# Attention order in one batch: keys ahead of group 3's first tiles, router turned later, the mask row on ScalarE

## The chip, the core and the metric

The kernel runs on one core of a Trainium2 chip. The metric is the device time of one execution in microseconds. It was 862.98 us (median of 3 runs, 857.77 to 863.03).

## The reference, cut to what matters

Eight sequences of 256 rows go through cross-attention with rotated queries and keys, grouped heads, a relative bias and a mask, and then through a mixture of eight experts, of which each row takes two.

```python
x = x + xattn(layernorm(x), ctx, Wq, Wk, Wv, Wo, rel_pos_bias, mask)
#   Q, K = rope(q @ Wq), rope(kv @ Wk)                  16 query heads, 4 key heads of 64
#   scores = Q K^T / 8 + bias[:, |i - j|], where(mask, scores, -1e9), softmax, @ V, @ Wo
x = x + moe(layernorm(x))
#   logits = silu(xt @ rw1 + rb1) @ rw2 + rb2           top 2 of 8, softmax over the two
#   h = silu(xt @ we1[e] + be1[e]);  h @ we2[e] + be2[e], weighted, added to xt
```

## The kernel before

It has two parts. The first does attention and routing, one sequence ("batch") at a time in `body(b, p, c, a)`, written out for b = 0 to 7 on each engine; the second runs the experts over the sorted rows and is not touched by the change.

A batch is a software pipeline of three. `body(b)` weighs the probabilities of batch b with its values; where `a` holds (all but the last) it also projects, rotates and turns queries and keys of batch b + 1; where `c` holds (all but the first) it finishes batch b - 1: output projection, second layernorm, router. Four groups of four heads follow each other. For a group g, `scores` (TensorE, L459) fills three banks S, head 3 using head 0's again, so it waits until VectorE has read head 0's two tiles. `score_tiles` (VectorE, L945) adds bias and mask and takes minima, two tiles a head; `exps` (ScalarE, L710) exponentiates; `turn_p` (TensorE, L470) transposes into the jobs T{g}0 to T{g}3, `pt_out` (ScalarE, L718) copies them out, `weigh_v` (TensorE, L480) multiplies by the values, `normalise_o` (VectorE, L955 and L957) scales the outputs, `turn_o` (TensorE, L493, jobs O0 to O3) transposes them and `heads_out` (ScalarE, L729) copies them out.

For the next batch `transposed_inputs` (L389, jobs XT and CT) is followed by `inputs_out` (ScalarE, L688), `project_q` (L405, Q0 to Q3) and `project_kv` (L415, KV0, KV1), which VectorE rotates (`rotate_q` L906 to L912, `rotate_kv` L922 to L931). ScalarE rounds (`q_high` L692, `k_high` L697), POOL subtracts the rounded part (`q_low` L1340, `k_low` L1346), TensorE turns (`turn`, L426 for QT0 to QT7, L437 for KT0 to KT3), and ScalarE (`qt_out`, L704) or VectorE (`kt_out`, L1034) copies out. For the batch before, VectorE runs `residual`, `spread`, `seed`, three steps `closer` of a reciprocal square root (L1008, L1013) and `normal_rows` (L1019 to L1026). Then TensorE turns the rows (LXT, L515), ScalarE copies them (`xt_out`), TensorE multiplies (`router_hidden`, Z, L526), ScalarE takes the gate (`gate`, L737 and L741), VectorE finishes it (`router_silu`, L1043), and logits (LG, L537) and counts (CNT) follow.

Every one of these jobs on TensorE takes the next of three banks X in turn, in the order of the list `STAGES`. A job waits until the job three places before it in that list has been emptied. So the place in `STAGES` settles whose copy a job waits for: before the change T23 takes the bank of Z, O1 that of KV1. Each engine works its own instructions strictly in the order in which they are written, so `STAGES` and the bodies of TensorE, ScalarE and VectorE have to agree.

POOL adds bias and mask for a whole group (`bias_and_mask`, L1332, two instructions), once the tiles of the group two before are read, and it waits for the mask row of a batch (`negm_b`, semaphore `nm_ready`). VectorE writes that row in `mask_of` (L888), between the last tiles of group 1 and `rotate_kv(0)`. SP's queue loads inputs and weights at the start, the mask's two loads (semaphore `ld_mask`) ninth and tenth.

Of the kernel before, what the change touches and what calls it, by code (L numbers as in the profile page):

```python
# [36 lines left out]
NEG = 1e30  # L37
# [94 lines left out]
def build(nc, t, out):  # L132
    ctx = ExitStack()
    with ctx:
# [73 lines left out]
        with attn:  # L208
# [166 lines left out]
            def _(pe):  # L375
# [198 lines left out]
                def body(b, p, c, a):  # L574
# [38 lines left out]
                    weigh_v(win, b, p, 1, 2)  # L613
                    if a:
                        project_kv(win, b + 1, 1)
                    weigh_v(win, b, p, 1, 3)
# [3 lines left out]
                    turn_p(win, b, 2, 1)  # L620
                    scores(b, 3, rest)
                    turn_o(win, "O1", b, 1)
                    if a:
                        turn(win, b + 1, "QT0")
                    if c:
                        turn_xt(win, b - 1, 1 - p)
                    if a:
                        turn(win, b + 1, "KT0", "QT4")
                    weigh_v(win, b, p, 2, 0)
                    turn_p(win, b, 2, 2)  # L630
                    if c:
                        router_hidden(win, b - 1)
                    if a:
                        turn(win, b + 1, "KT1", "QT1")
                    weigh_v(win, b, p, 2, 1)
                    turn_p(win, b, 2, 3)
                    if a:
                        turn(win, b + 1, "KT2", "QT5")
                    weigh_v(win, b, p, 2, 2)
                    if a:  # L640
                        turn(win, b + 1, "KT3", "QT2")
                    weigh_v(win, b, p, 2, 3)
# [40 lines left out]
            def _(act):  # L683
                def inputs_out(win):
# [70 lines left out]
                act.dma_start(tb[:], shifted).then_inc(ld_tb, 16)  # L755
                pro = Prologue()
# [16 lines left out]
                def body(b, p, c, a):  # L773
# [3 lines left out]
                    if a:  # L777
                        inputs_out(win)
# [26 lines left out]

                    exps(b, 3, range(0, 2))
                    pt_out(win, b, 2, 0)
                    pt_out(win, b, 2, 1)
                    exps(b, 3, range(2, 4))
                    heads_out(win, "O1", 1)  # L810
                    if a:
                        qt_out(win, 0)
                    if c:
                        xt_out(win)
                    exps(b, 3, range(4, 6))
# [3 lines left out]
                    if c:  # L819
                        gate(win, b - 1)  # L820
                    exps(b, 3, range(6, 8))
                    if a:
                        qt_out(win, 1)
                    pt_out(win, b, 2, 3)
                    if a:
# [3 lines left out]
                    if a:  # L829
                        exps(b + 1, 0, range(0, 4))  # L830
                    pt_out(win, b, 3, 0)
# [856 lines left out]
```

## Time and profile before

| | us |
|---|---|
| median of 3 runs | 862.98 (857.77 to 863.03) |
| profiled execution | 866.31 |
| its span, first to last instruction | 864.5 |
| TensorE (PE) busy | 744.3, 86% |
| VectorE (DVE) busy | 528.4, 61% |
| ScalarE (ACT) busy | 398.3, 46% |
| GpSimd (POOL) busy | 330.3, 38% |
| mean granted TensorE clock | 0.917 |

PE is TensorE's matmuls, PEld its weight loads, DVE is VectorE, ACT ScalarE, POOL GpSimd, SP SyncE; L with a number is a line of the kernel. The granted clock is a share of TensorE's full speed, which it holds at one of two levels, 1.0 (2.4 GHz) and 0.5 (1.2 GHz); a mean between them mixes the two. Times in a timeline count from the first instruction. The attention part ends at about 600 us, the experts follow.

### The profile page before, as it was taken

To read this page: it belongs to the slowest core of one execution; us is meant where nothing else is said; L and a number is where in the kernel's file an instruction comes from. 1 tells how busy PE (TensorE), PEld (TensorE's weight loads), DVE (VectorE), ACT (ScalarE), POOL (GpSimd) and SP (SyncE) were. 2 spreads that over 40 slices of the span, in tenths; PEclk is the share of its full clock that TensorE was granted. 3 is DMA by queue.
4 is the path that set the end of the run, shared out by engine and by line. 5 is a ranking of instruction groups with operands and counts; after the bars stand their busy time and mean duration, and the time that the engine had idled before them with its cause. 6 is when DMAs were issued, how large, how long until landed. Compare 5 with 4: busy or idle time off the path is not lost. (4 is left out here: it accounts for less than half of the span.)

```text
span 864.5 us, 15077 instructions
## 1 busy us (share of the span) xinstructions
PE 744.3 (86%) x4914; PEld 651.6 (75%) x4914; DVE 528.4 (61%) x1713; ACT 398.3 (46%) x809; POOL 330.3 (38%) x223
## 2 busy tenths in 40 slices
PE   5677998998989899789799899862698999889994
PEld 2466986886967787777698699751698898789994
DVE  5865467467576566666565653424667766897663
ACT  2445554554642663653465554402446345564331
POOL 1816424354444544534625624121131331323233
PEclk9879699999989899989899989975699999999997
DMA  8999200010010010000000000710226224643331
GB/s 287 344 336 335 61 13 13 2 38 1 13 38 1 13 38 1 13 26 1 13 26 1 13 20 7 256 38 25 74 43 212 56 43 135 177 132 48 49 49 12
DMA packets 54237, 64.93 MB, mean 75 GB/s; under 512 B 4224, under 2 KB 50464, under 8 KB 54048
## 3 DMA queue, kind: packets, MB, share of 16 engines
q1 hardware_dynamic: 36912, 39.93, 15.0%
q0 software_dynamic: 7296, 8.47, 5.7%
q10 hardware_dynamic: 9968, 15.76, 5.2%
q8 instruction: 33, 0.54, 0.3%
q14 instruction: 28, 0.23, 0.1%
HBM read 34.12 MB, written 31.07 MB: 75 GB/s over the span
## 5 line engine op out<-in xcount | busy, mean ns | idle before, releaser
L1332 POOL TENSOR_TENSOR bmask<-tb,negm_b 128x1024 f32<-128x1024 f32 x64 | 149.7, 2367 | 12.0 <-DVE nmin L945 11.8
L480 PEld LDWEIGHTS bank<-V,PT 128*128 128x128 f32 x1024 | 133.7, 203 | 12.8 <-issue 11.6
L1629 POOL DMA_INDIRECT out_y<-eo,tok x40 | 70.6, 1765 | 190.0 <-DVE eo L1582 183.9
L480 PE MATMUL bank<-V,PT 128*128 128x65 f32 x1024 | 138.5, 284 | 1.1 <-ACT PT L718 1.0
L710 ACT ACTIVATE tp<-tp,nmin 128x256 f32<-128x256 f32 x256 | 112.0, 499 | 52.1 <-DVE nmin L945 52.1
L1487 PE MATMUL bank<-W2hl,hh 128*128 128x512 f32 x304 | 111.1, 406 | 12.3 <-DVE hl L1567 12.3
L1547 ACT ACTIVATE h<-bank,b1p 128x256 f32<-128x256 f32 x152 | 71.2, 475 | 102.5 <-PE bank L1476 102.4
L945 DVE CUSTOM_DVE_ANT_0 tp<-bank,bmask 128x256 f32<-128x256 f32 x256 | 93.3, 419 | 31.6 <-PE bank L459 30.0
L718 ACT ACTIVATE PT<-bank 128x512 f32<-128x512 f32 x128 | 72.1, 589 | 63.9 <-PE bank L470 63.9
L1340 POOL TENSOR_TENSOR qhl<-qr,qhl 128x512 fp32r<-128x512 f32 x32 | 40.8, 1275 | 140.6 <-ACT qhl L692 140.6
L459 PE MATMUL bank<-KT,QT 128*128 128x256 f32 x512 | 84.9, 313 | 4.7 <-DVE nmin L945 4.6
L1476 PE MATMUL bank<-xh,W1h 128*128 128x256 f32 x304 | 86.6, 285 | 2.6 <-DVE xl L1559 1.5
L470 PE MATMUL bank<-consts,tp 128*128 128x128 f32 x512 | 76.4, 284 | 12.8 <-DVE kr L931 6.5
L1489 PE MATMUL bank<-W2hl,hl 128*128 128x256 f32 x304 | 86.2, 283 | 0.0
L1476 PE MATMUL bank<-xh,W1l 128*128 128x256 f32 x304 | 86.0, 283 | 0.0
L1476 PE MATMUL bank<-xl,W1h 128*128 128x256 f32 x304 | 86.0, 283 | 0.0
L1362 POOL DMA_INDIRECT xs_dram<-row,slot x32 | 31.4, 982 | 123.6 <-issue 107.6
L1487 PEld LDWEIGHTS bank<-W2hl,hh 128*128 128x128 f32 x304 | 57.9, 190 | 27.2 <-DVE hl L1567 13.9
L459 PEld LDWEIGHTS bank<-KT,QT 128*128 128x128 f32 x512 | 71.4, 206 | 8.8 <-DVE nmin L945 7.2
L470 PEld LDWEIGHTS bank<-consts,tp 128*128 128x128 f32 x512 | 61.9, 149 | 19.0 <-DVE xtT L1043 7.1
L405 PE MATMUL bank<-wq,xnT 128*128 128x512 f32 x128 | 66.2, 645 | 0.5 <-ACT PT L718 0.5
L1476 PEld LDWEIGHTS bank<-xh,W1h 128*128 128x128 f32 x304 | 58.2, 192 | 4.5 <-DVE xl L1559 1.9
(175 smaller groups left out, 1323.4 us busy)
## 6 DMA issues: line engine op xcount, KB each, us to landing
xs_dram<-pad SPq DMA_DIRECT2D x8, 2340.0 KB, 20.6
tb<-in_we ACTq DMA_DIRECT2D x6, 1024.0 KB, 6.3
bmask<-in_we ACTq DMA_DIRECT2D x6, 1024.0 KB, 6.0
xs<-xs_dram SPq DMA_DIRECT2D x20, 260.0 KB, 2.8
tb<-sym_dram ACTq DMA_DIRECT2D x1, 3072.0 KB, 20.7
cb<-in_ctx SPq DMA_DIRECT2D x8, 256.0 KB, 4.1
out_y<-x SPq DMA_DIRECT2D x8, 256.0 KB, 2.1
tb<-in_we SPq DMA_DIRECT2D x2, 1024.0 KB, 9.0
```

Source lines behind the costliest of these rows:

```text
L459: last = pe.matmul(S[i % len(S)][:, qt * N:(qt + 1) * N], QT[:, GROUPS * g + i, qt * P:(qt + 1) * P], KT[:, hl, g, :], start=hl == 0, stop ...
L470: last = pe.transpose(bk[:, j * P:(j + 1) * P], tp[:, g % 2, 4 * hp + j, kc * P:(kc + 1) * P], ident[:])
L480: last = pe.matmul(PV[hp][:, j * (D + 1):(j + 1) * (D + 1)], PT[:, u, j * P:(j + 1) * P], V[:, p, kc, g, :], start=kc == 0 and j == 0, sto ...
L710: act.activation(tp[:, g % 2, j, :], tp[:, g % 2, j, :], ACT.Exp, bias=nmin[:, g % 2, j:j + 1], scale=-1.0).then_inc(ex, 1)
L718: act.activation(PT[:, u, :], bk[:], ACT.Copy).then_inc(done, 1)
L945: dve.tensor_tensor_reduce(out=tp[:, g % 2, j, :], in0=S[i % len(S)][:, qt * N:(qt + 1) * N], in1=bmask[:, g % 2, i, qt, :], scale=1.0, sc ...
L1332: last = pool.tensor_tensor(bmask[:, g % 2, :, qt, :], tb[:, heads, shift:shift + N][:, :, ::-1], negm_b[:, p, :].unsqueeze(1).broadcast_t ...
L1476: last = pe.matmul(HB[k % len(HB)][:, 0:TILE], w[:, p, d, k * P:(k + 1) * P], x[:, d, :], start=n == 0, stop=n == len(products) - 1)
L1487: pe.matmul(EO[s][:], hh[:, k, s * P:(s + 1) * P], W2hl[:, p, k].rearrange("p a n -> p (a n)"), start=k == 0, stop=k == HH - 1, skip_group ...
L1489: last = pe.matmul(EO[s][:, 0:DM], hl[:, k, s * P:(s + 1) * P], W2hl[:, p, k, 0, :], start=False, stop=k == HH - 1, skip_group_check=True)
L1547: act.activation(h[:, k, :], HB[k % len(HB)][:, 0:TILE], ACT.Silu, bias=b1p[:, e % 2, k:k + 1]).then_inc(h_ready, 1)
L1629: pool.indirect_dma_start(out=out_rows, out_offset=bass.IndirectOffsetOnAxis(ap=tok[:, s:s + 1], axis=0), in_=eo[:, s, :], in_offset=None, ...
```

## The change

The edits, all in the attention part:

- `STAGES`: QT0 goes ahead of O1, and LXT and Z go two places back. So T23 takes the bank of KT1, KT2 that of Z, and O1 that of T20.
- TensorE: `project_kv(1)` one `weigh_v` earlier; QT0 ahead of head 3's scores of group 3; KT0, QT4 and T22 ahead of LXT; KT1 ahead of Z; the turned keys one `weigh_v` later at the end.
- ScalarE: the copies and exponentials of group 3 in the matching order, and the next batch's first four exponentials in two halves around the copy of T30.
- `mask_of` moves from VectorE to ScalarE, as an activation of the copy kind with a scale and a bias. At the start it waits for `ld_mask` on ScalarE's queue, after the load of `tb` is issued and ahead of the copy of XT; in a batch it stands ahead of `inputs_out`.
- VectorE: `score_tiles(3, 0..1)` moves behind `closer(1)`, `rotate_kv(1)`, `closer(2)` and `normalise_o(1)`; `kt_out(0)` goes between head 2's and head 3's tiles, and `kt_out(1)` ahead of `router_silu`.

```diff
--- before.py
+++ after.py
@@ -57,7 +57,7 @@
 STAGES = [
     ["XT", "CT", "T00", "T01", "KV0", "O3", "T02", "T03", "Q0"],
     ["Q1", "Y", "T10", "T11", "O0", "Q2", "T12", "T13", "Q3", "KV1"],
-    ["T20", "T21", "O1", "QT0", "LXT", "KT0", "QT4", "T22", "Z", "KT1", "QT1", "T23", "KT2", "QT5", "KT3", "QT2", "QT6"],
+    ["T20", "T21", "QT0", "O1", "KT0", "QT4", "T22", "LXT", "KT1", "Z", "QT1", "T23", "KT2", "QT5", "KT3", "QT2", "QT6"],
     ["T30", "T31", "LG", "QT3", "T32", "O2", "QT7", "T33", "CNT"],
 ]
 ONLY_A = ["XT", "CT", "Q0", "Q1", "KV0", "Q2", "Q3", "KV1",
@@ -610,36 +610,38 @@
                     weigh_v(win, b, p, 1, 1)
                     if a:
                         project_q(win, b + 1, 3)
+                    if a:
+                        project_kv(win, b + 1, 1)
                     weigh_v(win, b, p, 1, 2)
-                    if a:
-                        project_kv(win, b + 1, 1)
                     weigh_v(win, b, p, 1, 3)
 
                     scores(b, 3, first)
                     turn_p(win, b, 2, 0)
                     turn_p(win, b, 2, 1)
+                    if a:
+                        turn(win, b + 1, "QT0")
                     scores(b, 3, rest)
                     turn_o(win, "O1", b, 1)
                     if a:
-                        turn(win, b + 1, "QT0")
+                        turn(win, b + 1, "KT0", "QT4")
+                    turn_p(win, b, 2, 2)
                     if c:
                         turn_xt(win, b - 1, 1 - p)
-                    if a:
-                        turn(win, b + 1, "KT0", "QT4")
                     weigh_v(win, b, p, 2, 0)
-                    turn_p(win, b, 2, 2)
+                    if a:
+                        turn(win, b + 1, "KT1")
                     if c:
                         router_hidden(win, b - 1)
                     if a:
-                        turn(win, b + 1, "KT1", "QT1")
+                        turn(win, b + 1, "QT1")
                     weigh_v(win, b, p, 2, 1)
                     turn_p(win, b, 2, 3)
+                    weigh_v(win, b, p, 2, 2)
                     if a:
                         turn(win, b + 1, "KT2", "QT5")
-                    weigh_v(win, b, p, 2, 2)
+                    weigh_v(win, b, p, 2, 3)
                     if a:
                         turn(win, b + 1, "KT3", "QT2")
-                    weigh_v(win, b, p, 2, 3)
                     if a:
                         turn(win, b + 1, "QT6")
                     if a:
@@ -681,6 +683,10 @@
 
             @block.scalar
             def _(act):
+                def mask_of(nb, p):
+
+                    act.activation(negm_b[:, p, :], mrow8[:, nb * N:(nb + 1) * N], ACT.Copy, bias=NEG, scale=-NEG).then_inc(nm_ready, 1)
+
                 def inputs_out(win):
                     for name, dst in (("XT", xnT), ("CT", cT)):
                         bk, done, came = result(win, name)
@@ -753,6 +759,8 @@
                 act.wait_ge(st_sym, 16)
                 shifted = bass.AP(sym_dram.tensor, 0, [[1, P], [2 * N, H], [1, N + P]])
                 act.dma_start(tb[:], shifted).then_inc(ld_tb, 16)
+                act.wait_ge(ld_mask, 32)
+                mask_of(0, 0)
                 pro = Prologue()
                 inputs_out(pro)
                 for tt in range(TT):
@@ -775,6 +783,7 @@
 
                     exps(b, 1, range(0, 2))
                     if a:
+                        mask_of(b + 1, 1 - p)
                         inputs_out(win)
                     pt_out(win, b, 0, 0)
                     pt_out(win, b, 0, 1)
@@ -803,32 +812,34 @@
                         q_high(win, b + 1, 3)
                         k_high(win, b + 1, 1)
 
+                    pt_out(win, b, 2, 0)
                     exps(b, 3, range(0, 2))
-                    pt_out(win, b, 2, 0)
                     pt_out(win, b, 2, 1)
+                    if a:
+                        qt_out(win, 0)
+                    heads_out(win, "O1", 1)
                     exps(b, 3, range(2, 4))
-                    heads_out(win, "O1", 1)
-                    if a:
-                        qt_out(win, 0)
+                    if a:
+                        qt_out(win, 4)
+                    pt_out(win, b, 2, 2)
                     if c:
                         xt_out(win)
                     exps(b, 3, range(4, 6))
-                    if a:
-                        qt_out(win, 4)
-                    pt_out(win, b, 2, 2)
                     if c:
                         gate(win, b - 1)
-                    exps(b, 3, range(6, 8))
                     if a:
                         qt_out(win, 1)
                     pt_out(win, b, 2, 3)
+                    exps(b, 3, range(6, 8))
                     if a:
                         for k in (5, 2, 6):
                             qt_out(win, k)
 
                     if a:
-                        exps(b + 1, 0, range(0, 4))
+                        exps(b + 1, 0, range(0, 2))
                     pt_out(win, b, 3, 0)
+                    if a:
+                        exps(b + 1, 0, range(2, 4))
                     pt_out(win, b, 3, 1)
                     if a:
                         qt_out(win, 3)
@@ -881,11 +892,6 @@
 
                     s = tensor[:, i:i + 1] if isinstance(i, int) else tensor[:, bass.ds(i, 1)]
                     return s.rearrange("p a d -> p (a d)") if len(s.shape) == 3 else s
-
-                def mask_of(nb, p):
-
-                    m = mrow8[:, nb * N:(nb + 1) * N] if isinstance(nb, int) else mrow8[:, bass.ds(nb * N, N)]
-                    dve.tensor_scalar(negm_b[:, p, :], m, -NEG, NEG, ALU.mult, ALU.add).then_inc(nm_ready, 1)
 
                 def halves_swapped(bk, heads):
                     return bk[:, 0:heads * D].rearrange("p (h a d) -> p h a d", h=heads, a=2)[:, :, ::-1, :]
@@ -1138,7 +1144,6 @@
                 dve.wait_ge(ld_mask, 32)
                 dve.tensor_copy(mcol[:], mu8[:]).then_inc(dstep, 1)
                 dve.wait_ge(dstep, steps.next())
-                mask_of(0, 0)
                 rotate_kv(pro, 0, 0, 0)
                 rotate_q(pro, 0, 2)
                 rotate_q(pro, 0, 3)
@@ -1163,7 +1168,6 @@
                         normalise_o(b - 1, 3)
                     score_tiles(b, 1, rest)
                     if a:
-                        mask_of(b + 1, 1 - p)
                         rotate_kv(win, b + 1, 1 - p, 0)
                         rotate_q(win, b + 1, 0)
 
@@ -1182,7 +1186,6 @@
                         closer(0)
                     if a:
                         rotate_q(win, b + 1, 3)
-                    score_tiles(b, 3, range(0, 2))
                     if c:
                         closer(1)
                     if a:
@@ -1190,16 +1193,20 @@
                     if c:
                         closer(2)
                     normalise_o(b, 1)
+                    score_tiles(b, 3, range(0, 2))
                     if c:
                         normal_rows(b - 1)
-                    score_tiles(b, 3, range(2, 4))
+                    score_tiles(b, 3, range(2, 3))
                     if a:
                         kt_out(win, 0)
+                    score_tiles(b, 3, range(3, 4))
+                    if a:
+                        kt_out(win, 1)
                     if c:
                         router_silu(win, b - 1)
                     if a:
-                        for k in range(1, 4):
-                            kt_out(win, k)
+                        kt_out(win, 2)
+                        kt_out(win, 3)
 
                     normalise_o(b, 2)
                     if a:
```

## Rows read from the trace of the kernel before

**Rows 1.** The page: busy time, share of the span and instructions of each engine.

```profile
PE 744.3 (86%) x4914; PEld 651.6 (75%) x4914; DVE 528.4 (61%) x1713; ACT 398.3 (46%) x809; POOL 330.3 (38%) x223
```

**Rows 2.** Waits: engine, line, for whom: us in total, times, longest.

```profile
PE bank L493 <- DVE ON L957: 24.6, 10, 3.0
...
PE bank L470 <- DVE kr L931: 6.5, 2, 3.3
```

**Rows 3.** Stretches: us, busy time per engine, then granted clock, DMA share, GB/s.

```profile
82.07:107.06 24.99, 24.21 (x161) 23.71 (x161) 10.90 (x34) 15.49 (x33) 14.15 (x8) 0.66 0.37 112
107.06:512.88 405.82, 371.79 (x2487) 319.05 (x2486) 246.13 (x931) 209.74 (x450) 186.02 (x127) 0.94 0.04 14
146.71:173.18 26.47, 24.55 (x191) 23.08 (x191) 13.22 (x58) 17.09 (x37) 11.64 (x7) 0.87 0.04 12
212.91:237.09 24.18, 22.81 (x191) 21.84 (x191) 13.22 (x59) 17.10 (x37) 11.69 (x7) 0.93 0.04 12
213.20:216.60 3.40, 3.40 (x23) 3.09 (x20) 2.79 (x11) 3.40 (x9) 2.85 (x4) 0.50 0.11 37
250.70:254.10 3.40, 3.40 (x7) 1.34 (x5) 0.00 (x0) 0.42 (x2) 0.00 (x0) 0.50 0.00 0
```

**Rows 4.** Timeline of TensorE, b = 2: start, us, what [idle before <- releaser].

```profile
209.17 0.72 PE L459 MATMUL bank<-KT,QT 128*128 128x256 f32 x4
212.91 0.84 PE L493 MATMUL bank<-consts,ON 128*128 128x128 f32 x4 [3.03 <-DVE ON L957]
...
222.17 0.66 PE L470 MATMUL bank<-consts,tp 128*128 128x128 f32 x4 [1.03 <-DVE xtT L1043]
...
226.28 1.66 PE L459 MATMUL bank<-KT,QT 128*128 128x256 f32 x12
```

**Rows 5.** Timeline of VectorE, same batch.

```profile
205.04 0.69 DVE L912 TENSOR_TENSOR qr<-bank,ra 128x512 f32<-128x512 f32 x1
...
209.21 0.35 DVE L1008 SCALAR_TENSOR_TENSOR nw<-nw 128x1 f32<-128x1 f32 x2
...
209.67 0.48 DVE L922 SCALAR_TENSOR_TENSOR ra<-bank,mcol,rope 128x256 f32<-128x256 f32 x1
...
211.12 0.34 DVE L1008 SCALAR_TENSOR_TENSOR nw<-nw 128x1 f32<-128x1 f32 x2
...
212.68 0.15 DVE L1019 SCALAR_TENSOR_TENSOR nw<-mv,nw 128x2 f32<-128x2 f32 x1
...
212.94 0.99 DVE L1026 TENSOR_SCALAR row<-x,nw 128x256 f32<-128x256 f32 x2
```

**Rows 6.** Timeline of POOL, same batch.

```profile
206.47 1.28 POOL L1340 TENSOR_TENSOR qhl<-qr,qhl 128x512 fp32r<-128x512 f32 x1 [3.06 <-ACT qhl L692]
212.04 1.41 POOL L1346 TENSOR_TENSOR kdup<-kr,kdup 128x256 fp32r<-128x256 f32 x2 [4.28 <-ACT kdup L697]
...
215.81 9.34 POOL L1332 TENSOR_TENSOR bmask<-tb,negm_b 128x1024 f32<-128x1024 f32 x4
```

**Rows 7.** One line: ns min/median/max. Then groups by line: us busy, mean ns.

```profile
L888 DVE TENSOR_SCALAR negm_b<-mrow x8: 286/290/5099, 19.4 to 451.2; 128x256 f32<-128x256 uint8 x8
...
L697 ACT ACTIVATE kdup<-kr 128x256 fp32r<-128x256 f32 x32 | 11.5, 408 | 36.0 <-DVE kr L931 36.0
```

**Rows 8.** Timeline of ScalarE, batch b = 2.

```profile
220.49 0.63 ACT L741 ACTIVATE sg<-sg 128x512 f32<-128x512 f32 x1
```

**Rows 9.** Timeline of VectorE, then POOL, batch b = 3.

```profile
242.62 5.10 DVE L888 TENSOR_SCALAR negm_b<-mrow 128x256 f32<-128x256 uint8 x1
...
242.89 4.67 POOL L1332 TENSOR_TENSOR bmask<-tb,negm_b 128x1024 f32<-128x1024 f32 x2
```

**Rows 10.** The start: SP's issue, issue to landing (DMA view), ScalarE's first copy.

```profile
6.51 0.54 SPq L321 DMA_DIRECT2D mrow<-in_mask  x1
...
mrow<-in_mask SPq DMA_DIRECT2D x1, 256.0 KB, 7.0
...
10.31 0.60 ACT L688 ACTIVATE xnT<-bank 128x512 f32<-128x512 f32 x1 [7.10 <-PE bank L389]
```

More of the change, by code:

```diff
@@ L612, in body @@
                         project_q(win, b + 1, 3)
-                    weigh_v(win, b, p, 1, 2)
                     if a:
                         project_kv(win, b + 1, 1)
+                    weigh_v(win, b, p, 1, 2)
                     weigh_v(win, b, p, 1, 3)
@@ L623, in body @@
                     if a:
-                        turn(win, b + 1, "QT0")
+                        turn(win, b + 1, "KT0", "QT4")
+                    turn_p(win, b, 2, 2)
                     if c:
                         turn_xt(win, b - 1, 1 - p)
+                    weigh_v(win, b, p, 2, 0)
                     if a:
-                        turn(win, b + 1, "KT0", "QT4")
-                    weigh_v(win, b, p, 2, 0)
-                    turn_p(win, b, 2, 2)
+                        turn(win, b + 1, "KT1")
                     if c:
@@ L804, in body @@
                         k_high(win, b + 1, 1)
+                    pt_out(win, b, 2, 0)
                     exps(b, 3, range(0, 2))
-                    pt_out(win, b, 2, 0)
                     pt_out(win, b, 2, 1)
-                    exps(b, 3, range(2, 4))
-                    heads_out(win, "O1", 1)
                     if a:
                         qt_out(win, 0)
-                    if c:
-                        xt_out(win)
-                    exps(b, 3, range(4, 6))
+                    heads_out(win, "O1", 1)
+                    exps(b, 3, range(2, 4))
                     if a:
@@ L819, in body @@
                     if c:
+                        xt_out(win)
+                    exps(b, 3, range(4, 6))
+                    if c:
                         gate(win, b - 1)
-                    exps(b, 3, range(6, 8))
                     if a:
```

## The prediction

> **What bounds the kernel now.** I began with the page: TensorE is busy for 86% of the span, well above the other engines [rows 1], so in the attention part I looked for what keeps TensorE from working and what slows it. The list of waits gives the first: the two lines to see are turning a group's outputs (L493), which waits for VectorE's scaled outputs, 24.6 us in ten waits, and turning probabilities (L470), which waits twice, 3.3 us each, for rotated keys [rows 2]. The stretches give the second, TensorE's granted clock. From the start of `body(1)`'s first scores to the same place in `body(7)` are 405.8 us, six batches, at a mean clock of 0.94; the rest of `body(0)` after its O1 has 0.66 [rows 3]. A wait at O1 is followed by a stretch at the lower of the two levels (0.50, 1.2 GHz) [rows 3]. The timeline of one batch (b = 2) shows where: scores of group 3's last head from 209.17, then 3.03 us of nothing until O1 at 212.91, and a second wait of 1.03 us at T23, which needs the bank that `router_silu` empties [rows 4]. The next batch's scores begin at 226.28. Both waits recur in all six batches b = 1 to 6.
>
> Why O1 is late is in VectorE's timeline [rows 5]. `normalise_o(b, 1)` stands behind `score_tiles(b, 3, 0..1)`, a step of `closer`, `rotate_kv(1)` and another `closer`, and VectorE sat idle before those tiles, because scores of group 3 come late. The keys that it could have rotated then were projected only at the end of group 1.
>
> **The O1 stretch, worked out for b = 2.** The change projects the keys one `weigh_v` earlier, and VectorE goes on without the tiles. Steps are taken as differences of starts [rows 5]: the last query rotation ends at 205.73, so what follows starts at 205.65; `closer(1)` 0.46 (209.21 to 209.67); `rotate_kv` 1.45 (209.67 to 211.12), 206.11 to 207.56; `closer(2)` 0.46, and 0.2 more because POOL's subtraction runs from 206.47 to 207.75 [rows 6] and I assume that it blocks this kind of instruction; `normalise_o(1)` 1.10 (what 211.12 to 212.68 leaves after a `closer`). Outputs are scaled at 209.3 and no longer at 212.8. Then two tiles (head 0) until about 210.05.
>
> TensorE comes to head 3 at 209.6 (209.17 plus one QT of 0.4), and it needs head 0's tiles read, since both use the same score bank: a new wait of 0.45. Behind it KT0, QT4, T22 and LXT each need a bank that ScalarE or VectorE empties, in the new order just ahead of them; chaining copies of 0.6 to 0.7 us gives 0.1, 0.1, 0.2 and 0.35. KT2 now needs what T23 needed, `router_silu`. Before, it ended 8.2 us after `normal_rows` did (213.93 to about 222.1 [rows 4, 5]). `normal_rows` now starts at 210.7, after four tiles of 0.35, and ends at 211.65, since its 0.99 holds 0.25 of waiting for POOL (212.04 to 213.45 [rows 6]). So `router_silu` ends at 219.9, or at 218.9 without the part at 0.50. TensorE comes there at 219.2: the old stretch from 209.17 to 226.28 is 17.1, less 4.1 idle and 1.7 of clock 11.3 of work, of which about 2.6 come after KT2's start; 209.17 + 8.7 + 1.2 of waits and a little for their ends. I take a wait of 0.35. The next scores wait for KT3's copy, 0.35. New idle time 1.9 per batch, with 1 and 3.5 as ends. Removed are 3.03 and 1.03. Net 2.2 a batch, 13.0 for six.
>
> The clock: a stretch of L us at mean clock c loses about L(1 - c). O1 to the next batch's first scores is 24.18 at 0.93 in two batches (b = 2, 4), 1.7 lost, so 22.5 at full clock; the other four are each over 26, like the 26.47 of b = 1 [rows 3], 4.0 lost. That makes 2 x 1.7 + 4 x 4.0 = 19.4. Where the stretch took 24.18, the 1.7 is no more than the 3.40 us at 0.50 behind O1 [rows 3], so that T23's 1.03 cost no clock there, and the new waits are each at most half as long. I let 5 us of loss remain, 14.4 gained; ends 0 and 19.4.
>
> `body(0)` after its O1 loses 24.99 x 0.34 = 8.5 [rows 3]; I take 7. Of the ten waits' 24.6 us the six take 18.2; the other four share 6.4. I take 1.3 each for the first and the last batch.
>
> **The mask.** On VectorE it takes 290 ns in the median and 5099 at most [rows 7]; two of the eight are that long. One is in b = 3: it starts at 242.62 and ends at 247.72, while POOL adds bias and mask from 242.89 to 247.56 [rows 9]. It finishes 0.16 after POOL does. `rotate_kv` stands behind it, the bank of T03 behind that, and TensorE waits 3.3 us [rows 2], then runs at 0.50 from 250.7 [rows 3]. On ScalarE the nearest row is 128x256, 408 ns [rows 7], with the smaller part of a 128x512 row of 630 ns as a lower end (0.3) and twice the row as an upper (0.8). It stands ahead of the copies of XT and CT, behind which two PT copies and a heads copy are queued and the next KV0 on TensorE; the scores and turned probabilities before KV0 cover it, and without that cover it would cost 0.4 a batch. ScalarE's copy at 220.49 took 0.63 during POOL's additions (215.81 to 225.15) [rows 6, 8], so I expect no block there. Gain: 2 x 3.3 = 6.5, and 2 x 1.7 = 3.4 of clock.
>
> The Trainium skill, "SBUF — State Buffer", Terms, says that VectorE and GpSimd contend for one pair of ports, the loser blocked for the winner's whole instruction, while ScalarE has its own; the 5.10 us agree. The Trainium skill, "ScalarE: Activation LUTs", Rules for kernel authors, would keep a multiply and add on VectorE. By that rule the move would lose 0.12 us eight times, an estimate of 1 us from the two rows, and the sum would be 834; the two collisions speak against it here.
>
> **The start.** ScalarE now waits for both mask loads ahead of the first XT copy. The mask row's load is issued at 6.51 and takes 7.0, so it lands at 13.5; the copy began at 10.31 [rows 10]. With the mask it begins at 13.9, 3.6 later. Behind it are the first projections, every rotation, the first bias additions and `body(0)`: nothing absorbs it. TensorE, idle meanwhile, may stay at its lower level longer, up to 1.7 more. I take 4.0; ends 3.6 and 5.3. The large load of `tb` is issued ahead of the new wait and keeps its place; no other step that moves issues a DMA, and the orders of SP and POOL stay as they are.
>
> **Sum.** 13.0 (idle at O1 and T23) + 14.4 (its clock) + 6.5 + 3.4 (T03) + 1.3 + 7.0 (`body(0)`) + 1.3 (`body(7)`) - 4.0 (start) = 42.9. The profiled execution took 866.31 (span 864.5), 0.4% above the median of 862.98: 866.3 - 42.9 = 823. The expert part is untouched.
>
> **Rivals.**
> 1. The clock falls all the same. The new waits are short but many, and in `body(0)` the mean was 0.66 although TensorE was busy in 24.21 of 24.99 us [rows 3]: it stayed low though there was work. Against: the 1.03 us of idling above, passed unharmed. Without the 14.4 and the 7.0: 845.
> 2. `closer(2)` or what follows falls onto POOL's key subtraction, 1.41 us [rows 6]; my margin there is 0.2 to 0.3 us. The subtraction follows `rotate_kv` by the 0.8 that ScalarE's rounding takes, so at 208.4, and `closer(2)` ends at 208.2. O1 is then 1.4 later in six batches, 8.4, and up to 1.7 of clock each: 832 to 842.
> 3. The mask is blocked on ScalarE too, so that T03 waits as before: 9.9 back, 833. Against it is the copy at 220.49.
> 4. The other side: KT2 behind `router_silu`. Router hidden, tanh, its scaling on ScalarE and `router_silu` are now a chain that the next batch's scores stand behind. Each us past 219.2 costs one us in six batches; at 7.1 us (226.3) the whole gain is gone, and beyond that it is slower, at 10 us by 17 us (883). For it: that chain ended at 222.1 before. Against: it starts 2 to 3 us earlier.
>
> **How the numbers follow.** Forecast 0.58, clock 0.22, POOL's block 0.09, mask 0.04, `router_silu` 0.07. The first four are all faster by over 1%, which is about what a measurement of this kernel can tell from no change: 0.93. Of the last, half each is same and slower: 0.04 and 0.03. The range goes from 807 (the forecast less 5 of clock, 5 of new idle time, 3 since the median lies below the profiled time, and 3 for the first and last batch) to 847 (rival 1 with the start's upper end).
>
> **What would show it.** Right: the wait L493 on VectorE falls from 24.6 to under 5 us, L470's wait on rotated keys is gone, no wait of 1.0 at T23, a small one of L459 on VectorE's tiles, the mean clock of six batches above 0.96, the batch near 61 us for a mean of 67.6 (405.82 / 6), the first XT copy at 14. Wrong: new waits of L437 or L426 over 1 us, a mask on ScalarE longer than 0.8 us, `body(0)` still at 0.66, or KT2 waiting for L1043.

## The result, and the profile after

The kernel after takes 809.8 us in the median (808.8 to 815.0), the kernel before 862.9 beside it: a ratio of 0.942, 95% interval 0.938 to 0.946. The profiled execution took 808.76 us with a span of 806.8, for 866.31 and 864.5 before. The forecast was 823.

The page of the kernel after, busy time and two of the strips of 40 slices (TensorE busy, granted clock):

```profile
PE 718.2 (89%) x4914; PEld 628.7 (78%) x4914; DVE 514.3 (64%) x1705; ACT 396.8 (49%) x817; POOL 330.0 (41%) x223
...
PE   3859999999999999999999999535989998899994
...
PEclk9869999999999999999999999856999999999997
```

TensorE has the same 4914 matmuls as in [rows 1], in 26 us less of busy time; its mean clock over the span rose from 0.917 to 0.952. From the fourth to the 25th slice, some 500 us and so into the last batch, its strip shows nothing but 9. Behind that, between the last batch and the experts, it idles as before.

Stretches of the kernel after (columns as in [rows 3]): `body(0)` from the transposed rows to the next batch's scores, the six batches, and one stretch from group 3's scores to the next batch's scores, b = 2.

```profile
52.55:102.21 49.66, 47.20 (x336) 40.04 (x337) 30.68 (x102) 32.18 (x70) 26.34 (x16) 0.96 0.83 256
102.21:459.74 357.53, 352.38 (x2487) 301.97 (x2487) 233.00 (x928) 208.72 (x456) 185.46 (x127) 1.00 0.05 16
195.40:210.67 15.27, 14.43 (x122) 13.24 (x122) 9.67 (x39) 11.14 (x25) 12.88 (x9) 1.00 0.06 19
```

The six batches took 405.82 us at a clock of 0.94 [rows 3] and take 357.53 at 1.00: 59.6 each. TensorE's idle time in them (length less busy) fell from 34.0 to 5.2 us, its busy time from 371.8 to 352.4 for the same 2487 matmuls. The third stretch was 19.4 us long before (206.86 to 226.28).

TensorE's timeline, kernel after, b = 2:

```profile
198.48 0.74 PE L459 MATMUL bank<-KT,QT 128*128 128x256 f32 x4 [0.24 <-DVE nmin L951]
199.06 0.60 PE L493 MATMUL bank<-consts,ON 128*128 128x128 f32 x4
...
201.37 0.66 PE L515 MATMUL bank<-consts,row 128*128 128x128 f32 x4 [0.19 <-DVE KT L1040]
...
206.03 0.61 PE L470 MATMUL bank<-consts,tp 128*128 128x128 f32 x4
...
210.67 1.67 PE L459 MATMUL bank<-KT,QT 128*128 128x256 f32 x12 [0.31 <-ACT QT L710]
```

O1 (L493) and T23 (L470), which waited 3.03 and 1.03 us in [rows 4], wait for nothing. Over the whole trace the ten waits of L493 for VectorE, 24.6 us [rows 2], are two, of 2.3 us together, and neither lies in these six batches. What is new is small: 0.24 at head 3, 0.19 at the router's rows, 0.31 at the next scores.

VectorE's timeline, kernel after, same batch:

```profile
193.58 0.69 DVE L918 TENSOR_TENSOR qr<-bank,ra 128x512 f32<-128x512 f32 x1
194.19 0.34 DVE L1014 SCALAR_TENSOR_TENSOR nw<-nw 128x1 f32<-128x1 f32 x2
...
194.64 0.48 DVE L928 SCALAR_TENSOR_TENSOR ra<-bank,mcol,rope 128x256 f32<-128x256 f32 x1
...
196.10 0.35 DVE L1014 SCALAR_TENSOR_TENSOR nw<-nw 128x1 f32<-128x1 f32 x2
...
197.31 0.42 DVE L963 TENSOR_TENSOR ON<-bank,rl 128x256 f32<-128x256 f32 x1
197.66 0.41 DVE L951 CUSTOM_DVE_ANT_0 tp<-bank,bmask 128x256 f32<-128x256 f32 x1
```

This is [rows 5] in the new order, and the walk of the prediction can be laid beside it: from the last query rotation (193.58; 205.04 before) the outputs are scaled after 4.15 us, where the working had 4.26.

The mask row, on one line (ns min/median/max), and the start on ScalarE and TensorE, kernel after:

```profile
L688 ACT ACTIVATE negm_b<-mrow x8: 399/402/416, 14.7 to 402.0; 128x256 f32<-128x256 uint8 x8
```

```profile
14.71 0.42 ACT L688 ACTIVATE negm_b<-mrow 128x256 f32<-128x256 uint8 x1 [11.61 <-DMA mrow<-in_mask]
15.03 0.58 ACT L694 ACTIVATE xnT<-bank 128x512 f32<-128x512 f32 x1
...
15.76 5.20 PE L405 MATMUL bank<-wq,xnT 128*128 128x512 f32 x8 [4.65 <-ACT xnT L694]
```

The first copy of ScalarE, at 10.31 in [rows 10], comes at 15.03, and `body(0)`'s transposed rows at 52.55 for 48.29.

The span's 57.7 us, by these times: start -4.3, `body(0)` 9.1 (58.77 to 49.66), six batches 48.3, from there to the expert part 3.9 (94.46 to 90.54), expert part 0.7.

### The profile page after: what moved, and what is told of

It reads as the page before. It is cut to its first block and busy times, and to the rows that moved or that the text cites. A ratio compares the mean times of both kernels' runs of the same rounds, so it can differ in the third digit from the quotient of the medians.

```text
span 806.8 us, 15085 instructions
## 1 busy us (share of the span) xinstructions
PE 718.2 (89%) x4914; PEld 628.7 (78%) x4914; DVE 514.3 (64%) x1705; ACT 396.8 (49%) x817; POOL 330.0 (41%) x223
## 5 line engine op out<-in xcount | busy, mean ns | idle before, releaser
L480 PEld LDWEIGHTS bank<-V,PT 128*128 128x128 f32 x1024 | 123.7, 192 | 7.5 <-issue 7.1
L480 PE MATMUL bank<-V,PT 128*128 128x65 f32 x1024 | 127.6, 272 | 0.4 <-ACT PT L724 0.3
L459 PE MATMUL bank<-KT,QT 128*128 128x256 f32 x512 | 82.6, 307 | 7.0 <-DVE nmin L951 4.7
L459 PEld LDWEIGHTS bank<-KT,QT 128*128 128x128 f32 x512 | 69.4, 201 | 12.6 <-DVE nmin L951 8.0
L470 PE MATMUL bank<-consts,tp 128*128 128x128 f32 x512 | 73.6, 277 | 0.2 <-DVE kr L937 0.2
L405 PE MATMUL bank<-wq,xnT 128*128 128x512 f32 x128 | 62.3, 613 | 5.1 <-ACT xnT L694 4.6
L470 PEld LDWEIGHTS bank<-consts,tp 128*128 128x128 f32 x512 | 58.8, 144 | 6.8 <-issue 4.2
```

The source lines that it names most:

```text
L459: last = pe.matmul(S[i % len(S)][:, qt * N:(qt + 1) * N], QT[:, GROUPS * g + i, qt * P:(qt + 1) * P], KT[:, hl, g, :], start=hl == 0, stop ...
L470: last = pe.transpose(bk[:, j * P:(j + 1) * P], tp[:, g % 2, 4 * hp + j, kc * P:(kc + 1) * P], ident[:])
L480: last = pe.matmul(PV[hp][:, j * (D + 1):(j + 1) * (D + 1)], PT[:, u, j * P:(j + 1) * P], V[:, p, kc, g, :], start=kc == 0 and j == 0, sto ...
```

## Experiments

Ratios are to the kernel before, run beside each on the same chip, where it took 855 to 868 us.

**VectorE's order undone.** The kernel after with

```diff
+                    score_tiles(b, 3, range(0, 2))
                     if c:
                         closer(1)
...
                     normalise_o(b, 1)
-                    score_tiles(b, 3, range(0, 2))
```

> The kernel after with one edit undone: VectorE takes the first two pairs of group 3's tiles ahead of closer(1) again, so that the key rotation and the scaling of group 1's outputs come behind them; TensorE's and ScalarE's order stay as after. My theory (the wait ahead of O1 is the lateness of that scaling on VectorE): the wait ahead of O1 comes back in the six batches, 1.5 to 3 us each though QT0 now stands ahead of it, with the half clock behind it: 825 to 850 us. Rival (the order of TensorE and ScalarE removed the wait): within 3 us of the kernel after, 807 to 813 us.

Measured: 842.1 us, 0.977 (0.970 to 0.985), so by the ratios 31 of the 53 us that the change gained are gone again. TensorE's timeline of that kernel, b = 2:

```profile
212.86 0.54 PE L426 MATMUL bank<-identr,qhl 128*128 128x128 f32 x4 [1.85 <-DVE kr L937]
...
214.50 1.09 PE L493 MATMUL bank<-consts,ON 128*128 128x128 f32 x4 [0.56 <-DVE ON L963]
```

The wait is back in all six batches, most of it at QT0, which needs a bank that the late key rotation empties, the rest at O1; behind it stands half clock in five of the six.

**VectorE's order alone.** The kernel before with VectorE's two tiles behind the chain, and with the one copy on ScalarE that would otherwise wait for them ahead of their exponentials:

```diff
-                    score_tiles(b, 3, range(0, 2))
                     if c:
                         closer(1)
...
                     normalise_o(b, 1)
+                    score_tiles(b, 3, range(0, 2))
...
-                    exps(b, 3, range(0, 2))
                     pt_out(win, b, 2, 0)
+                    exps(b, 3, range(0, 2))
```

> The kernel before with VectorE's part of the new order alone: its first two tiles of group 3 stand behind the key rotation and the scaling of group 1's outputs, and ScalarE takes the first turned probabilities of group 2 ahead of the two exponentials of those tiles, so that they wait for nothing. TensorE's order, the router and the mask row stay as before. My theory (the wait ahead of O1 is this scaling coming late): O1 waits under 0.5 us, the scores of head 3 wait some 0.7 us for the later tiles instead, the wait at T23 of 1.0 us stays, and most of the half clock behind O1 goes: 825 to 842 us. Rival (without TensorE's filler of keys and queries the wait only moves to head 3 of the scores): 3 us stay there, 855 to 868 us.

Measured: 821.7 us, 0.955 (0.949 to 0.961). These two lines moved bring 39 of the 53 us. Its timeline of TensorE, b = 2:

```profile
196.08 0.74 PE L459 MATMUL bank<-KT,QT 128*128 128x256 f32 x4 [0.67 <-DVE nmin L945]
196.65 0.60 PE L493 MATMUL bank<-consts,ON 128*128 128x128 f32 x4
...
205.11 0.66 PE L470 MATMUL bank<-consts,tp 128*128 128x128 f32 x4 [1.04 <-DVE xtT L1043]
```

The 3.03 us became 0.67, and no O1 of batches 1 to 6 has half clock behind it, though T23 still waits 1.04. Three of the five batches that can be counted from XT to XT (b = 1 to 5) take 60.8 us; one has a fall behind CNT and the next a wait at T03 (both below).

**Filler instead of idling.** The kernel before, with extra transposes in `turn_o` ahead of O1's own:

```diff
+                    if name == "O1" and b > 0:
+                        for i in range(40):
+                            pe.transpose(bk[:, (i % 4) * P:(i % 4 + 1) * P], ident[:], ident[:])
                     pe.wait_ge(pvf, 8 * b + 2 * g + 2)
```

> The kernel before with 40 transposes of the identity put into TensorE's wait ahead of O1 in batches 1 to 7, written into the bank that O1 overwrites right behind; nothing else waits for them, and everything that O1 waits for comes as late as before. They are extra work. My theory (TensorE's clock falls behind O1 because TensorE idles there): O1 comes no earlier, but the half clock that follows it in every batch is gone, which was worth about 19 us in the sum over six batches: 840 to 850 us. Rival (the half clock follows from the kind of work behind O1, or from the waits at T23 and T03): it stays and the time is 858 to 868 us.

Measured: 859.2 us, 0.998 (0.993 to 1.002), the profiled execution 850.5: no difference, where 840 to 850 was expected. I had sized the filler wrongly. Its stretches (five batches, then O1's surroundings in b = 2) and timeline:

```profile
106.35:433.26 326.91, 313.02 (x2273) 272.42 (x2271) 197.99 (x781) 174.94 (x376) 153.48 (x105) 1.00 0.05 15
206.86:226.25 19.39, 16.98 (x148) 16.15 (x149) 10.55 (x37) 11.96 (x26) 12.54 (x8) 1.00 0.04 14
```

```profile
208.24 4.59 PE L492 MATMUL bank<-consts 128*128 128x128 f32 x40 [1.38 <-DVE kr L934]
212.66 0.60 PE L496 MATMUL bank<-consts,ON 128*128 128x128 f32 x4
```

The bank comes free 1.38 us into the wait, and 40 transposes of 0.11 us then run until 212.66, though O1's inputs were there at 209.7. O1 is held up by some 2.8 us a batch, and still the batches (65.3 to 65.5) are no longer than those of before without a T03 wait (65.1 to 66.1): the clock stays at 1.00. The next kernel has 12 transposes in place of 40.

> The kernel before with 12 of the extra transposes ahead of O1 in place of 40. With 40 they took 4.4 us (0.11 us each), began 1.4 us into the wait, when their bank comes free, and held O1 up by some 2.8 us; all half-clock stretches of the batches were gone in that profile, and a batch took 65.4 us. Twelve take 1.3 us and end just before O1's inputs are there. Theory (the clock falls behind O1 because TensorE idles there, and what is left of the wait does not bring the fall back): a batch takes about 62.6 us, as O1 comes 2.8 us earlier at full clock, and the kernel 828 to 842 us. Rival (1.4 us of idle time and the wait of 1.0 us at T23 are enough for the clock to fall): half-clock stretches in most batches, 845 to 862 us.

Measured: 849.1 us, 0.985 (0.979 to 0.992). Stretch of five batches, and timeline of b = 2:

```profile
108.08:432.02 323.94, 303.65 (x2132) 259.70 (x2131) 202.54 (x781) 174.61 (x376) 153.52 (x105) 0.99 0.05 15
```

```profile
208.04 1.53 PE L492 MATMUL bank<-consts 128*128 128x128 f32 x12 [1.39 <-DVE kr L934]
209.59 0.66 PE L496 MATMUL bank<-consts,ON 128*128 128x128 f32 x4
```

O1 starts 2.9 us after the scores of head 3 end (3.0 before), so it is the clock that differs: no O1 with filler has half clock behind it, and a batch takes 63.4 us for at least 65.1. By the ratio, the clock behind O1 cost the kernel before 12.7 us (7 to 18); the sum had 14.4. The time lies 7 us above the range that was expected: I had 62.6 a batch, and there is one wait at T03. A second profile of the kernel before (below) also has one such wait; against it the same five batches are 11.6 us shorter (335.5 to 323.9).

**The router turned early again.** The kernel after, with the router's rows and hidden layer at their old places; TensorE's part of the edit is shown, `STAGES` and `xt_out` on ScalarE move to match:

```diff
                     turn_o(win, "O1", b, 1)
+                    if c:
+                        turn_xt(win, b - 1, 1 - p)
                     if a:
                         turn(win, b + 1, "KT0", "QT4")
                     turn_p(win, b, 2, 2)
-                    if c:
-                        turn_xt(win, b - 1, 1 - p)
                     weigh_v(win, b, p, 2, 0)
+                    if c:
+                        router_hidden(win, b - 1)
                     if a:
                         turn(win, b + 1, "KT1")
-                    if c:
-                        router_hidden(win, b - 1)
```

> The kernel after with the router's two steps at their old places on TensorE and ScalarE: its rows turned straight behind O1 and its hidden layer ahead of KT1; VectorE's order stays as after. My theory (turning the router later is what took the wait at T23 away, because T23 then takes the bank of a key tile and not that of the router's hidden layer): the wait at T23 comes back at 0.5 to 1.5 us and a wait of up to 0.6 us stands ahead of the router's turn, in six batches, with some half clock behind it: 814 to 830 us. Rival (the waits went with the earlier scaling of group 1's outputs): 807 to 812 us.

Measured: 819.7 us, 0.954 (0.948 to 0.959). Its timeline, b = 2:

```profile
201.50 0.63 PE L515 MATMUL bank<-consts,row 128*128 128x128 f32 x4 [0.53 <-DVE row L1032]
...
203.14 0.66 PE L470 MATMUL bank<-consts,tp 128*128 128x128 f32 x4 [0.37 <-ACT xtT L729]
...
209.00 0.66 PE L470 MATMUL bank<-consts,tp 128*128 128x128 f32 x4 [1.04 <-DVE xtT L1049]
```

T23's wait is back unchanged, though the outputs of group 1 are early: it belongs to the router's place. With it and the 0.53 and 0.37 a batch is 1.4 us longer (60.9 for 59.5, XT to XT), and the kernel some 10 us; about 2.5 of these, in two batches, go with a fall of the clock behind CNT (below), which the kernel after has only at the start of its last batch.

**Keys projected late again.** The kernel after, with `project_kv(b + 1, 1)` behind `weigh_v(b, p, 1, 2)`.

> The kernel after with one edit undone: TensorE projects the second half of the keys behind the third weighing of group 1 again, not ahead of it. My theory (this step only keeps VectorE from waiting for the keys): in the kernel after, the projection ends at 193.86 us and VectorE takes it at 194.64; 0.9 us later it would come at about 194.7, so VectorE loses some 0.1 us, TensorE's wait at head 3 of group 3 grows from 0.24 to 0.4 us at most, the clock stays, and the time is 807 to 813 us. Rival (the early keys are what took the wait ahead of O1 away): 0.9 us a batch more of idle time and half clock behind it, 815 to 830 us.

Measured: 812.7 us, 0.946 (0.941 to 0.951). Head 3 waits 0.37 to 0.39 us for 0.24. Its interval overlaps that of the kernel after, so by itself this step is worth little here.

**The mask row alone.** The kernel before, with the mask row written by ScalarE as in the change.

> The kernel before with one edit: the mask row is written by ScalarE, all eight times; the order of group 3 and of the router stays as before. My theory (the mask on VectorE met GpSimd's additions in two of the batches, and each meeting cost TensorE a wait and a stretch at half clock behind it): the two long waits at T03 go, with the slow stretch behind each, about 10 us in all, and the start comes some 4.3 us later, because ScalarE's first copy then stands behind the wait for the mask row: 855 to 860 us. The wait of about 3 us of TensorE ahead of O1 and the half clock behind it stay in all six batches. Rival (the mask was not what the additions blocked, or the wait only moves to another operation of VectorE): the two T03 waits stay in some form and the late start is added, 865 to 869 us.

Measured: 862.0 us, 1.001 (0.998 to 1.005): no difference. The waits at T03 are gone in its profile and the start is 3.4 us later, where 4.3 was expected, but the sum does not come out. The five batches from b = 1 to 5 take 332.4 us, 6.9 less than in the profile ahead of the prediction; the late start takes half of that back. Each of them takes 66.3 to 66.7, none 65.1: two, b = 2 and 4, have a fall behind the wait at T23 that the profile ahead of the prediction does not have there. TensorE's timeline, b = 2, with the clock at 0.50 from 227.4 to 234.1:

```profile
226.15 0.66 PE L470 MATMUL bank<-consts,tp 128*128 128x128 f32 x4 [1.04 <-DVE xtT L1045]
```

Two more runs say more of T03.

**The kernel before, once more.**

> The kernel before, unchanged, for a second profile: its runs lie between 855 and 868 us, and the one profiled ahead of the prediction took 866.3 and had two waits of 3.3 us at T03. If those waits make the spread, a run near 856 us has none of them and one near 861 has one, and each costs 4 to 6 us with the half clock behind it. If the spread is something else, their number stays two whatever the time.

Measured: 858.7 us, and from its list of waits:

```profile
PE bank L470 <- DVE kr L931: 3.3, 1, 3.3
```

One wait, not two, and 7.6 us less: one execution has more such waits than the next, and the one that I priced had two. Against this one the mask's move saves some 3 us in the same five batches, as much as the late start costs. What decides it shows in the kernel after **with the mask on VectorE**:

> The kernel after with one edit undone: the mask row is written by VectorE again, all eight times; the new order stays. My theory (the two collisions of before came about because a stretch at half clock late in the batch ahead had shifted the mask row against GpSimd's additions; with TensorE at full clock the row is written clear of them and takes about 0.3 us): no T03 wait over 1 us, the start is back (first copy of ScalarE near 10.3 us) and the time is 804 to 808 us. Rival (the collision belongs to the place in the order, not to the shift): the mask takes 4 to 5 us in several batches, TensorE waits 3 us or more at T03 with half clock behind it, 820 to 840 us.

Measured: 812.2 us, 0.947 (0.940 to 0.954), between the two ranges that were expected: one T03 wait of 3.3 us in its profile. Its stretches ahead of that wait, with the same place in the batch ahead as the first line, then TensorE, VectorE and POOL there:

```profile
240.60:275.30 34.70, 33.89 (x265) 29.77 (x263) 23.87 (x99) 22.15 (x48) 16.47 (x11) 1.00 0.03 9
300.00:334.70 34.70, 33.88 (x265) 29.78 (x264) 23.89 (x99) 22.12 (x48) 16.44 (x11) 1.00 0.03 9
334.70:338.10 3.40, 3.40 (x18) 3.40 (x18) 2.21 (x13) 0.93 (x2) 1.98 (x2) 0.50 0.12 39
```

```profile
333.70 0.37 PE L552 MATMUL bank<-Macc,ones 128*128 128x8 f32 x2
333.93 1.24 PE L480 MATMUL bank<-V,PT 128*128 128x65 f32 x8
```

```profile
280.31 0.29 DVE L892 TENSOR_SCALAR negm_b<-mrow 128x256 f32<-128x256 uint8 x1
...
340.46 5.02 DVE L892 TENSOR_SCALAR negm_b<-mrow 128x256 f32<-128x256 uint8 x1
```

```profile
280.26 0.96 POOL L1369 DMA_INDIRECT xs_dram<-row,slot  x1 [0.30 <-issue]
281.25 4.68 POOL L1339 TENSOR_TENSOR bmask<-tb,negm_b 128x1024 f32<-128x1024 f32 x2
...
339.64 0.97 POOL L1369 DMA_INDIRECT xs_dram<-row,slot  x1 [0.30 <-issue]
340.64 4.67 POOL L1339 TENSOR_TENSOR bmask<-tb,negm_b 128x1024 f32<-128x1024 f32 x2
```

In the batch ahead the mask starts 0.94 us before POOL's additions and is through in 0.29. Here TensorE ran 3.4 us at half clock right behind CNT (L549 to L552), the tiles ahead of the mask came late, the mask starts 0.18 us before the additions and lasts 5.02. In both batches the additions begin as soon as POOL's indirect transfers are through (281.22 and 340.61); that is the mask's margin, and tiles that come 0.8 us later against these transfers use it up. The two batches take 60.7 and 64.7 us where the others take 59.4, 6.6 in all. Five profiles of this study have such waits, six in all: the kernel before (two, then one), and, with one each, VectorE's order alone, the 12 transposes and this one. Each of the six follows such a fall behind CNT. With the mask on ScalarE the same fall costs some 1.3 us: with the router early, XT of one batch to the next takes 62.2 and 62.1 us where it happens, 60.7 to 61.2 elsewhere. So the mask's move takes away what a fall there sets off, not a fixed 9.9 us.

**The first mask later.** The kernel after with

```diff
-                act.wait_ge(ld_mask, 32)
-                mask_of(0, 0)
                 pro = Prologue()
                 inputs_out(pro)
+                act.wait_ge(ld_mask, 32)
+                mask_of(0, 0)
```

> The kernel after with the first mask row, and the wait for its load, moved behind ScalarE's first two copies (xnT and cT of batch 0); everything else as after. My theory (the start lost its 4.3 us because those copies stand behind the wait for the mask row's load): the first copy of ScalarE is back near 10.3 us, the first scores come about 4 us earlier, and the time is 804 to 807 us. Rival (something else, such as GpSimd's need of the mask row, bounds the start): 808 to 811 us.

Measured: 808.1 us, 0.941 (0.935 to 0.947), span 804.0. The first copy is back at 10.28 and the transposed rows of `body(0)` come at 47.54, 5.0 us earlier; of that 2.3 is lost again between the last batch and the expert part, where the clock was lower (0.78 for 0.82). It is the lowest median of the study, but its interval does not part it from the kernel after.

**A shorter start.** That kernel with the statistics of batches 2 to 7 moved out of the prologue:

```diff
-                gather_stats(range(TT, B * TT))
+                gather_stats(range(TT, 2 * TT))
                 score_tiles(0, 0)
-                scale_and_shift(range(TT, B * TT))
+                scale_and_shift(range(TT, 2 * TT))
```

with both for `range(2 * TT, B * TT)` in batch 0, behind group 2's tiles and ahead of `normalise(2)`.

> The kernel after, with the first mask row behind ScalarE's first two copies, and with the row statistics of batches 2 to 7 taken off VectorE's start: their sums stand behind the tiles of group 2 of batch 0, the rest of the normalisation at that batch's end. At the start VectorE does those of batch 1 alone. In the profile with the mask row moved, TensorE's first tiles waited 1.9 us for the sums of all 14 blocks (4.7 us) and the transposed rows of batch 1 another 5.6 us for the rest (about 8 us of VectorE's chain). If that chain bounds the start: the turn of batch 1's rows comes 5 to 8 us earlier, near 41 us, and the time is 799 to 804 us. Rival (the moved work delays group 3's tiles of batch 0, or GpSimd's additions bound the start): 805 to 812 us.

Measured: 811.0 us, 0.942 (0.936 to 0.948): nothing gained. VectorE and POOL in its start:

```profile
37.16 0.42 DVE L951 CUSTOM_DVE_ANT_0 tp<-bank,bmask 128x256 f32<-128x256 f32 x1
...
37.51 0.24 DVE L1116 BATCH_NORM_AGGREGATE mv<-st 128x2 f32<-128x6 f32 x2
...
38.01 2.28 DVE L871 TENSOR_SCALAR rstd<-nwt 128x2 int32<-128x2 int32 x1
40.33 2.27 DVE L873 TENSOR_SCALAR rstd<-rstd 128x2 int32<-128x2 int32 x1
```

```profile
28.61 13.97 POOL L1343 TENSOR_TENSOR bmask<-tb,negm_b 128x1024 f32<-128x1024 f32 x6
```

The tiles come earlier, but two operations on two numbers a partition, 0.17 us each at the start of the kernel, last 2.28 and 2.27, each until one of POOL's additions ends. The transposed rows of batch 1 come only 1.5 us earlier (46.09), and TensorE then waits 2.3 us for those of batch 2 (at 101.15). POOL's additions are part of what bounds this start: without them the two operations would be 4.2 us shorter.

## Why the prediction held, and where it was off

- **O1.** The cause was named rightly: the late scaling on VectorE. Undoing that order gives the wait back, and doing it alone (with the ScalarE copy that goes with it) brings 39 of the 53 us.
- **New idle time 1.9 per batch.** This is the term that was mis-sized: it is 0.86 (5.15 over six). Head 3 waits 0.24 for a forecast 0.45, LXT 0.19 for 0.35, KT2 0.10 for 0.35, the next scores 0.31 for 0.35, and KT0, QT4 and T22 nothing for 0.4. I had chained the copies one behind the other at the moment when TensorE comes; they were done sooner. That is 6.2 us. The idle time of the six batches fell by 28.9, where 13.0 and 6.5 were forecast; the other 3.2 us are waits of before that I had not counted, such as that of QT3, 0.33 a batch.
- **The clock.** "I let 5 us of loss remain": none did. In six batches busy time fell by 19.4 us, for 14.4 and 3.4. That it comes so near is in part luck: with nothing left the prediction's own prices add up to 22.8, 3.4 too many, and the 5 held back made up for that. That the clock follows the idling ahead of O1 is what the filler of 12 transposes shows; rival 1 falls. "Passed unharmed" holds for T23's wait in b = 2 and 4, not for all of that trace: in b = 6 a second fall stands behind it, at 0.50 from 496.5 to 503.3, and O1 to the next body's scores reads 0.81:

```profile
486.10:512.88 26.78, 25.70 (x191) 24.79 (x191) 12.58 (x56) 17.11 (x37) 11.69 (x7) 0.81 0.04 11
```

- **T23 and the router.** Moving the router's rows and hidden layer took T23's wait away; KT2 waits 0.10 us for `router_silu`, so rival 4 did not cost anything to speak of; but no slack is left there either. The router's place is worth up to 10 us.
- **POOL's block on `closer(2)`** (rival 2) did not happen: its pair at 196.10 takes 0.35 us, and POOL's key subtraction begins at 197.02. Nor did the 0.2 us come that the working had added for the query subtraction, which runs until 196.29 here. That POOL can hold up this operation is seen in the same batch, in `closer(0)` (VectorE, then POOL):

```profile
190.60 1.37 DVE L1014 SCALAR_TENSOR_TENSOR nw<-nw 128x1 f32<-128x1 f32 x2
```

```profile
190.68 1.27 POOL L1347 TENSOR_TENSOR qhl<-qr,qhl 128x512 fp32r<-128x512 f32 x1 [3.13 <-ACT qhl L698]
...
195.01 1.28 POOL L1347 TENSOR_TENSOR qhl<-qr,qhl 128x512 fp32r<-128x512 f32 x1 [3.06 <-ACT qhl L698]
197.02 1.42 POOL L1353 TENSOR_TENSOR kdup<-kr,kdup 128x256 fp32r<-128x256 f32 x2 [0.72 <-ACT kdup L703]
```

- **The mask.** 402 ns on ScalarE, against a nearest row of 408, and T03 does not wait: rival 3 did not happen. The test is weaker than it reads: in seven profiles none of the 56 mask rows on ScalarE runs while POOL adds, so that whether the additions would block it there was not tried. Other work of ScalarE on SBUF alone does run then, in the kernel after, and is not held up: ten keys rounded (L703, 128x256) take 408 ns in the median against 407 clear of the additions, 97 exponentials 499 against 498. But "2 x 3.3 = 6.5, and 2 x 1.7 = 3.4 of clock" was the price of one execution with two collisions, and alone it measures as nothing, the start that it delays included. The Trainium skill, "ScalarE: Activation LUTs", Rules for kernel authors, would have it on VectorE. The trace agrees for the time of one operation by itself (290 for 402 ns); the six that met POOL's additions lasted 4.82 to 5.12 us. Between the two places the medians differ by 4.1 us, at an equal start (808.1 and 812.2), with intervals that overlap.
- **`body(0)`, start, rest.** 9.1 for 8.3; -4.3 for -4.0; and from the last batch to the expert part 3.9 for 1.3. Of these 3.9, 1.7 are TensorE's busy time (62.22 to 60.51) and the rest idle time; which waits made it up stays open.

By the two profiles the sum was 42.9 and the result 57.7. By the medians it is 53.0: the profiled execution of before lies 3.4 us above its median, that of after 1.1 below, so some of what I counted as gain was that execution's own.

## What to carry to other kernels

When a fast engine waits, look at the order of the engine that it waits for: moving two tiles behind a short chain on VectorE was worth 39 of 53 us, and no work was taken out. Price the clock with the wait: a stall of 3 us on TensorE brought a slow stretch behind it that cost about 2 us more (12.7 us over the seven batches with filler). And before a rare long wait is priced from one profile, find what sets it off, and whether it comes in each execution.

## What was not expected of the hardware

The clock also fell where TensorE did not wait: right behind CNT, after 34.7 us with 33.88 busy, in one batch of a kernel and not in the batch before it with the same work (33.89 of 34.70). Each of the thirteen profiles has one or two such falls between the end of `body(0)` and the start of the last batch. What decides between the batches stays open.

POOL's additions blocked some operations of VectorE and not others. The mask row and the two int32 operations, all on SBUF alone, lasted until an addition ended, while a tile that also reads PSUM (0.42) and a BATCH_NORM_AGGREGATE (0.24) went through at their usual time. The Trainium skill, "SBUF — State Buffer", SBUF: two separate sides, names a condition: VectorE takes the pair of ports that it shares with GpSimd in a faster mode that uses both of its ports, or with two inputs from SBUF. The rows agree as far as they go; in which mode the blocked operations ran no row shows. By the record the mask row began 0.18 us ahead of the additions, and it still lasted through both.

What TensorE bore: in the kernel with 12 transposes a wait of 1.39 us, and with VectorE's order alone one of 1.04 at T23, were followed by no fall; the wait of 1.85 at QT0 with VectorE's order undone was in five batches of six. The same wait did not always cost the same: T23's 1.04 us was followed by a fall in 4 of 18 batches where O1 had waited 3.0 us some 10 us earlier (both profiles of the kernel before, and the one with the mask alone), and in none of 24 where O1 had not idled so long (either filler, VectorE's order alone, the router early).
